# Down weights split once and streamed from DRAM, with Y blocks on one engine and loads and gathers in another order

### Which function is being tuned?

```
x: (64, 32, 512) f32
y  = causal_conv(x * mask, K) + D * x * mask, masked again   # K from a state-space model, per channel h
x  = x + (silu(y @ Wgate.T) * (y @ Wup.T)) @ Wdown.T         # 512 -> 1376 -> 512
xa = x @ weight[adapter_id[b]].T                             # one of 8 adapters per batch row
x  = x + sum over e of onehot_top1(xa @ route) * (xa @ A_e.T) @ B_e
```

### Which lines change?

The raw down weights are loaded once, split during the first gate/up stage, and the pairs of halves are written to a DRAM tensor, from which all 44 steps load both halves at once (512 KB) into four slots; slots 1 to 3 lie in regions that gate/up uses. Y blocks of the second pair of tiles are formed and split by DVE alone, as are the last quarter of the first pair's. Weight blocks 0 and 1 are loaded and split ahead of the convolution. Adapter 7's weight is loaded before the first Toeplitz load, and its product still follows the convolution; its copy moves into the first gate/up block. The last 12 of the 16 convolution pairs become a TensorE loop of three rounds. A third buffer for gathers is added, and gathers, logits, routing, the loads of x and some products of gate/up change their places.

```diff
+        ds = [sb("ds0", [P, 2, L], F32R, r_ds), sb("ds1", [P, 2, L], F32R, r_wlo + 7168),
+              sb("ds2", [P, 2, L], F32R, r_st), sb("ds3", [P, 2, L], F32R, r_st + 4096)]
+        mb2 = sb("mb2", [P, GB, C, Z], F32, r_uy + 24576)
+        ds_dram = nc.dram_tensor("ds_dram", [F, P, 2 * L], F32)
...
+        def ds_at(m):
+            d, j = divmod(m, 2 * F)
+            return j % 4, 16 * (d * (6 if j % 4 < 2 else 5) + j // 4 + 1)
...                                                        # group_mb
-                return mb0, mb0_in, 64 * (g + 3)
+                return [mb0, mb2][g % 2], [mb0_in, mb2_in][g % 2], 64 * (g // 2 + [3, 1][g % 2])
...                                                        # SP
+            load_we(7)
             sp.wait_ge(k_out, 32)
...
+            def store_wd(f):
+                sp.wait_ge(wdlo_done, f + 1)
+                sp.dma_start(ds_dram[f], wd_pair[:, :, :].rearrange("p i d -> p (i d)").bitcast(F32)).then_inc(ds_out, 16)
+
+            def load_ds(m):
+                d, j = divmod(m, 2 * F)
+                if j == 0 and d:
+                    left_step(sp, 2 * F - 1)
+                if j == 1:
+                    sp.wait_ge(p3_done, d * F + F - 1)
+                if j in (2, 3):
+                    sp.wait_ge(wlo_done, part_count(d, F - 1, PART_D))
+                if j >= 4:
+                    left_step(sp, m - 4)
+                if m < F:
+                    sp.wait_ge(ds_out, 16 * (m + 1))
+                slot, _ = ds_at(m)
+                sp.dma_start(ds[slot][:, :, :].rearrange("p i d -> p (i d)").bitcast(F32), ds_dram[m % F]).then_inc(ds_in[slot], 16)
...
-            for pair in range(4):
-                load_toep(pair)
+            load_toep(0)
+            load_toep(1)
+            load_w(0, 0)
+            load_toep(2)
+            load_toep(3)
             load_u(1)
+            load_w(0, 1)
...
-            for m in range(2, 2 * F):
-                load_wd(m)
-                if m == F + 1:
+            for m in range(4, 2 * F):
+                load_ds(m)
+                if m == 2 * F - 3:
+                    load_w(1, 0)
+                if m == 2 * F - 2:
+                    load_w(1, 1)
+                if m == F + 7:
                     sp.wait_ge(ylo_done, Y1_ALL)
-                    sp.wait_ge(ylo_pool, 2 * len(Y_POOL))
                     load_x(1)
...                                                        # dve_split_step, act_split_step
-            dve.wait_ge(dshi_done, m + 1)
-            dve.tensor_tensor(ds_lo[s][:, :], wd_raw[:, s, :], ds_hi[s][:, :].bitcast(F32), ALU.subtract).then_inc(dslo_done, 1)
-            act.wait_ge(wd_in[s], 16 * (m // 2 + 1))
-            act.activation(ds_hi[s][:, :], wd_raw[:, s, :], ACT.Copy).then_inc(dshi_done, 1)
...                                                        # dve_down
-                if t == 0 and f >= 3:
-                    dve_split_y(dve, 1, (f - 3) // 4, (f - 3) % 4)
+                if t == 0:
+                    for i in range((f - 2) * 16 // 9, (f - 1) * 16 // 9):
+                        dve_y1(dve, i)
+                if t == 1 and f in (3, 5, 6, 7):
+                    for i in ((16, 17), None, (18, 19), (20,), (21,))[f - 3]:
+                        dve_y1(dve, i)
...                                                        # POOL
-            for g in range(1, G):
-                gather(2, g)
-            for g in range(G - 1):
-                gather(3, g)
-            pool.wait_ge(h_o_done, 2 * F)
-            gather(3, G - 1)
+            gather(2, 1)
+            for m, t, g in ((3, 2, 2), (6, 2, 3), (F + 1, 3, 0), (F + 3, 3, 1), (F + 5, 3, 2), (F + 7, 3, 3)):
+                if (t, g) == (3, G - 1):
+                    pool.wait_ge(h_o_done, 2 * F)
+                left_step(pool, 2 * F + m)
+                gather(t, g)
...                                                        # PE, gate/up
-                if d and 2 <= f < 6:
-                    pe_logits(pe, 1, f - 2)
+                if d and f in (2, 3, 5, 6):
+                    pe_logits(pe, 1, (0, 1, None, 2, 3)[f - 2])
...                                                        # PE, convolution
-            for pair in range(PAIRS):
-                s = pair % 4
...
+                                         uy[:, :, bass.ds(pair * 2 + k, 1), 0:C - i, :].rearrange("p d o c b -> p d (o c b)"),
...
+            for s in range(4):
+                conv(s, s, True)
+            with pe.Fori(1, PAIRS // 4) as i:
+                pe.wait_ge(ut_in, i * 16 + 16)
+                for s in range(4):
+                    conv(i * 4 + s, s, False)
             aw(7)
```

More of the change, by code:

```diff
@@ L190, in build @@
         x1_in = [sem(f"x1_in{i}") for i in range(2)]
-        mb0_in, mb1_in = sem("mb0_in"), sem("mb1_in")
+        mb0_in, mb1_in, mb2_in = sem("mb0_in"), sem("mb1_in"), sem("mb2_in")
+        ds_out, ds_in = sem("ds_out"), [sem(f"ds_in{i}") for i in range(4)]
         mby_in = [sem(f"mby_in{i}") for i in range(6)]
         out_done, last_out = sem("out_done"), sem("last_out")
-        k_out, aw_out = sem("k_out"), [sem(f"aw_out{i}") for i in range(4)]
+        k_out, aw_out, aw_out_late = sem("k_out"), [sem(f"aw_out{i}") for i in range(4)], sem("aw_out_late")
         s_step = sem("s_step")
@@ L372, in _ @@
                     load_u(pair // 4 + 1)
[L373 to L377, removed]
             sp.dma_start(b2_raw[:, :], b2).then_inc(b2_in, 16)
+            load_w(0, 2)
+            load_w(0, 3)
             sp.wait_ge(conv_done, PAIRS)
-            load_x(0)
-            for f in range(2, F):
-                load_w(0, f)
             load_wd(0)
             load_wd(1)
-            load_w(1, 0)
-            load_w(1, 1)
-            for m in range(2, 2 * F):
-                load_wd(m)
-                if m == F + 1:
+            sp.wait_ge(aw_copied, E)
+            sp.dma_start(aw_dram[:, 4 * C * Z:E * C * Z], aw_sb[:, :, :, :].rearrange("p e c z -> p (e c z)")).then_inc(aw_out_late, 16)
+            for f in range(F):
+                if f == F - 1:
+                    load_ds(0)
+                    load_ds(2)
+                    load_ds(3)
+                store_wd(f)
+                if f + 2 < F:
+                    load_wd(f + 2)
+                if f + 4 < F:
+                    load_w(0, f + 4)
+            load_ds(1)
+            sp.wait_ge(ds_out, 16 * F)
+            load_x(0)
+            for m in range(4, 2 * F):
[5 more added lines that the diff above has]
+                if m == F + 7:
                     sp.wait_ge(ylo_done, Y1_ALL)
-                    sp.wait_ge(ylo_pool, 2 * len(Y_POOL))
                     load_x(1)
             load_w(1, 2)
+            load_w(1, 3)
             store(0)
-            load_w(1, 3)
-            sp.wait_ge(out_done, 16 * C)
-            load_x(2)
             for f in range(4, F):
                 load_w(1, f)
-            load_wd(2 * F)
-            load_wd(2 * F + 1)
+                if f == 6:
+                    sp.wait_ge(out_done, 16 * C)
+                    load_x(2)
+            load_ds(2 * F)
+            load_ds(2 * F + 2)
+            load_ds(2 * F + 3)
+            load_ds(2 * F + 1)
             store(1)
@@ L404, in _ @@
             load_x(3)
-            for m in range(2 * F + 2, NT * F):
-                load_wd(m)
+            for m in range(2 * F + 4, NT * F):
+                load_ds(m)
             store(2)
@@ L504, in dve_split_y, with dve_t, dve_split_wd @@
                               ALU.subtract).then_inc(ylo_done, 1)
+        def dve_t(dve, d, q, block):
+            heads, n = y_heads(d, q), 16 * d + 4 * q
+            left, right, after = {Y_T1: (y_raw(d, None, heads), y_raw(d, Y_B11, heads), 0), Y_T2: (y_raw(d, Y_B22, heads), t_at(d, Y_T1), 1),
+                                  Y_T3: (y_raw(d, Y_B22, heads), y_raw(d, None, heads), 0), Y_T4: (y_raw(d, Y_B21, heads), t_at(d, Y_T2), 2)}[block]
+            if after:
+                dve.wait_ge(t_done, n + after)
+            dve.tensor_tensor(t_at(d, block), left, right, ALU.subtract).then_inc(t_done, 1)
+        def dve_split_wd(dve, f):
+            dve.wait_ge(wdhi_done, f + 1)
+            dve.tensor_tensor(wd_pair[:, 1, :], wd_raw[:, f % 2, :], wd_pair[:, 0, :].bitcast(F32), ALU.subtract).then_inc(wdlo_done, 1)
         def dve_split_step(dve, m):
@@ L548, in dve_gate_up @@
                 n, b = d * F + f, 2 * d * F
+                ahead = f < F - 1 and (d or f)
                 if d and f == 0:
@@ L556, in dve_gate_up @@
                     dve_odd_up(dve, n - 1, f - 1)
-                if f < F - 1:
+                if f == F:
+                    dve_even_gate(dve, n - 1, f - 1)
+                if ahead:
                     dve_split_w(dve, d, f + 1, PART_A)
+                if f >= 1:
+                    dve_even_h(dve, n - 1, f - 1)
                 if f == F:
                     dve_split_step(dve, b + 1)
-                if f >= 1:
```

(146 more changed lines are left out.)

153 lines of the change are left out of this document (65 added, 88 removed).

### What did one profiled run look like?

One profiled execution on the slowest core, in us unless ns is written; L12 is line 12 of the kernel. 1 busy time (PEld: TensorE's weight loads), 2 busy tenths in 40 slices (PEclk: granted clock), 3 DMA queues, 4 the chain that ended last, 5 costly groups with the idle time before them and its releaser, 6 DMA issues.

```text
span 483.3 us, 7711 instructions
## 1 busy us (share of the span) xinstructions
PE 449.2 (93%) x2766; PEld 380.3 (79%) x2766; DVE 298.7 (62%) x534; ACT 197.9 (41%) x358; POOL 145.8 (30%) x189
## 2 busy tenths in 40 slices
PE   8998999899999999969899995998999999979995
PEld 7988899688888887747677884777888877779994
DVE  7941559667566655798845854454656464466665
ACT  1420234655545443763233453343545343344510
POOL 2110245762432240285431327142332014410000
PEclk9999999999999999998999998899999999989999
DMA  8969994612111221522484254341135139952222
GB/s 254 410 224 372 372 354 160 203 44 89 43 45 50 81 88 26 185 69 81 157 262 116 88 197 157 99 150 39 74 114 178 62 92 322 319 199 84 70 88 88
DMA packets 31512, 73.81 MB, mean 153 GB/s; under 512 B 3796, under 2 KB 8180, under 8 KB 30708
## 3 DMA queue, kind: packets, MB, share of 16 engines
q1 hardware_dynamic: 25204, 53.27, 32.1%
q0 software_dynamic: 5120, 17.83, 11.7%
q10 hardware_dynamic: 1152, 2.23, 1.2%
HBM read 66.81 MB, written 6.50 MB: 152 GB/s over the span
## 4 chain that ended last, share of the span: by engine, by line
PE 63%; DVE 14%; DMA 12%; issue 4%; ACT 2%; POOL 2%; POOLq 1%; SPq 0%; ACTq 0%; DVEq 0%
PE bk L1149 13%; PE bk L1150 12%; PE bk L1151 12%; PE bk L1349 8%; PE bk L1237 5%; DMA wd_raw<-wd 4%; PE bk L1238 4%; PE bk L1239 4%; PE bk L1079 3%; DMA mb<-aw_dram 3%; DVE ds_lo L510 2%; DMA stage<-wgu 2%; DVE hs_lo L516 2%; DVE y_lo L503 1%; DVE small L645 1%
## 5 line engine op out<-in xcount | busy, mean ns | idle before, releaser
L1149 PE MATMUL bk<-y_hi,w_hi 128*128 128x512 f32 x308 | 121.4, 394 | 3.1 <-ACT both_sb L876 1.6
L1150 PE MATMUL bk<-y_lo,w_hi 128*128 128x512 f32 x308 | 120.4, 391 | 0.0
L1151 PE MATMUL bk<-y_hi,w_lo 128*128 128x512 f32 x308 | 120.2, 390 | 0.0
L1237 PE MATMUL bk<-hs_hi,ds_hi 128*128 128x512 f32 (+1 forms) x220 | 79.5, 361 | 10.6 <-DVE hs_lo L516 9.4
L1238 PE MATMUL bk<-hs_lo,ds_hi 128*128 128x512 f32 (+1 forms) x220 | 77.8, 354 | 0.0
L1239 PE MATMUL bk<-hs_hi,ds_lo 128*128 128x512 f32 (+1 forms) x220 | 77.6, 353 | 0.0
L1149 PEld LDWEIGHTS bk<-y_hi,w_hi 128*128 128x128 f32 x308 | 58.1, 189 | 17.2 <-issue 5.4
L1151 PEld LDWEIGHTS bk<-y_hi,w_lo 128*128 128x128 f32 x308 | 58.1, 189 | 12.3
L1150 PEld LDWEIGHTS bk<-y_lo,w_hi 128*128 128x128 f32 x308 | 58.1, 189 | 11.7
L510 DVE TENSOR_TENSOR ds_lo<-wd_raw,ds_hi 128x512 fp32r<-128x512 f32 x44 | 35.5, 806 | 47.7 <-ACT ds_hi L862 47.7
L498 DVE TENSOR_TENSOR w_lo<-stage,w_hi 128x512 fp32r<-128x512 f32 (+1 forms) x44 | 29.4, 667 | 54.4 <-ACT w_hi L845 54.2
(11 more groups left out here) (115 smaller groups left out, 620.2 us busy)
## 6 DMA issues: line engine op xcount, KB each, us to landing
stage<-wgu SPq DMA_DIRECT2D x22, 512.0 KB, 3.3
wd_raw<-wd SPq DMA_DIRECT2D x44, 256.0 KB, 2.8
mb<-aw_dram POOLq DMA_DIRECT2D x40, 272.0 KB, 3.7
toep<-k_dram SPq DMA_DIRECT2D x16, 512.0 KB, 6.4
mby<-aw_dram POOLq DMA_DIRECT2D x24, 272.0 KB, 4.2
we_sb<-we SPq DMA_DIRECT2D x6, 1024.0 KB, 9.6
uy<-ut SPq DMA_DIRECT2D x4, 1024.0 KB, 9.1
x<-xt SPq DMA_DIRECT2D x4, 1024.0 KB, 5.3
```

Source lines behind the costliest of these rows:

```text
L1149: pe.matmul(bank[:, :], w_hi[:, f % 2, w, rows], y_hi[:, y, c, :], start=(start and c == 0), stop=False, skip_group_check=True)
L1150: pe.matmul(bank[:, :], w_hi[:, f % 2, w, rows], y_lo[:, y, c, :], start=False, stop=False, skip_group_check=True)
L1151: last = pe.matmul(bank[:, :], w_lo[:, f % 2, w, rows], y_hi[:, y, c, :], start=False, stop=(c == 1), skip_group_check=True)
L1237: pe.matmul(sums_, ds_hi[s][:, d], hs_hi[s][:, tok], start=start, stop=False, skip_group_check=True)
```

### What were the times without the change?

| | |
|---|---|
| median of 3 runs | 483.76 us (482.74 to 486.09) |
| profiled execution | 485.18 us, span 483.3 us, mean granted TensorE clock 0.986 |
| TensorE products | 449.2 us busy, 93% of the span |
| VectorE / ScalarE / GpSimd | 298.7 (62%) / 197.9 (41%) / 145.8 us (30%) |
| chain of waits, by engine | PE 63%, DVE 14%, DMA 12%, issue 4%, ACT 2%, POOL 2% |
| DMA traffic | HBM read 66.81 MB, written 6.50 MB, 152 GB/s over the span |

### What happened to the run time?

New time over old: 0.9586, so faster.

| | before | changed |
|---|---|---|
| median of 4 runs | 484.65 us (482.74 to 486.09) | 464.15 us (462.86 to 466.81) |
| profiled execution, its span | 485.18 us, 483.3 us | 462.86 us, 461.2 us |
| mean granted TensorE clock | 0.986 | 0.993 |
| TensorE / VectorE / ScalarE / GpSimd busy | 449.2 / 298.7 / 197.9 / 145.8 us | 443.3 / 277.0 / 179.3 / 119.5 us |
| DMA traffic | 73.81 MB | 93.98 MB |

The ratio is 0.9586, 95% interval 0.9528 to 0.9644: 4.1% faster.

What follows compares the result with a forecast made beforehand. TensorE was taken to bound the kernel nearly everywhere, leaving only its gaps and slower-clock stretches to win. Sum: 483.8 - 5 - 8 - 2 + 2 + 2 = 472.8 us; predicted 473 us, range 463 to 485.

Steps and rivals of the forecast that it cites:

- the three counted gains: Savings forecast for TensorE: 5 us at 204 to 229 us, 8 us at 280 to 330, 2 us at 388 to 426.
- Tile 0's down product: 204 to 229 us: TensorE waits for VectorE's low half of h; gap plus clock 5.1 + 1.4 us, counted 5 saved.
- The second gate/up stage: 280 to 330 us: TensorE waits for gathered adapters; a third buffer and earlier gathers should save 8 us.
- Tile 2's down product: 388 to 426 us: 2.3 us gap, down weights and six gathers compete; spreading gathers against doubled loads, counted 2 us saved.
- The weight splits in the first gate/up stage: First gate/up stage: the splits fit under it because TensorE fills it; no cost counted.
- Tile 1's last steps: Down product: load queue waits for the last Y block before the loads of these steps; estimated 2 us lost.
- The prologue and the convolution: Before the convolution adapter 7 and two weight loads share DMA with Toeplitz loads; last twelve pairs become a loop; 2 us lost.
- The way to the other side: Convolution loop: address arithmetic outlasts the products; 96 products take 14.62 us, doubled would give 487 us; chance of slower 0.13.

### Why was the prediction right in direction and in which steps it missed?

The forecast was 473 us, in 463 to 485; measured were 464.15 us, ratio 0.9586 (0.9528 to 0.9644). The gains are about twice what it counted, and one loss is three times its estimate. That the time still lies 1 us inside the range is in part luck: the three counted gains came to 27.0 us and not 15, and the larger loss took back 4.9 of that.

The main cause of the measured gain is that the two down products and the second gate/up stage no longer wait for elementwise work and transfers made just in time: tile 0's down product went from 48.3 to 38.2 us, tile 2's from 45.6 to 38.7, the second gate/up from 126.4 to 116.3.

- Tile 0's down product, counted as 5 us for VectorE's late low halves, gave 10.1. The mechanism was right: VectorE, slowed from 0.68 to about 1.77 us an operation beside GpSimd, was late with the low half of h. Two things were missed. The sum looked at 25 us, 204 to 229, where the stage was 48, from 190 on; over all of it 6.9 us were gaps, and TensorE's own products took 3.2 us longer than in the changed kernel, at a granted clock of 0.96. And the two removed parts are not two prices: with GpSimd's share of Y put back alone the stage took 1.4 us more, with a weight split per step put back alone 0.3 us more, with both 7.6 us more. Either removal alone would have won most of that. With both put back the stage was still 2.5 us short of the old; about 1.9 of these lie where GpSimd formed the next gate/up weights' sums beside VectorE, whose operations took 1.12 to 1.21 us there before and about 0.7 with GpSimd at rest.
- The second gate/up stage, counted as 8 us for gathers, gave 10.1. With the old buffer and order of gathers the stage took 6.0 us more, so the new buffer and order are 6.0 of it. Of the other 4.1 us, 2.9 were also waits for gathers, 7.3 us in the kernel before and 4.4 with the old buffer and order in the changed one; which of the other moves shortened them was not tried.
- Tile 2's down product, counted as 2 us for spreading the gathers, gave 6.8, and by another mechanism. With all gathers crowded together again it took only 0.3 us more, at 382 GB/s. With the same crowd and each weight requested one step later it took 44.3 us, and with a weight split put back into every step about 1.1 us more. So it is the head start of the loads that keeps the stage short: now four slots are filled ahead, and loads that land in 7.1 us are in time. Before, a load was released by the split two steps earlier, and a turn of load and split took 6.1 to 6.65 us for two steps that need 5.4; that this loop was the old limit is read from the chain of waits, as no run put the old loads back. The sum also read only up to 426 us, at a clock of 1.00: from 427 to the end of the stage the clock was 0.85, which it did not count.
- The weight splits in the first gate/up stage are free, as forecast; that stage even became 2.7 us shorter, 1.5 of them a gap near its start that is gone, which the sum left out.
- Tile 1's last steps, estimated at 2 us more because the load queue waits for the last Y block, took 6.9 us more. That wait is in the trace, 7.1 us of the queue's time, but moving it and the load of x behind the weights brought only 1.0 us and no change of the kernel's time, 464.15 us. The step that failed is this term: Y's wait is not the only thing that holds the queue, and the DMA's load was not priced. The change also put the loads of the next gate/up weights ahead of the last two down weights. With x moved behind, the queue stood 11.9 us at the first of them, the down weight behind it was issued some 10 us after its slot was free, and TensorE waited 3.7 us for it; its clock then fell to 0.63 over 4.6 us. Four groups of gathers, x and the doubled weights kept the DMA at 389 to 420 GB/s around that gap, and this weight took 6.15 us to land where the quickest took 3.4. How the rest of the loss divides between the order of the queue and the load on the DMA stays open: no run moved the gate/up loads or took bytes away.
- The prologue and the convolution, counted as 2 us more, took 1.3 more. The way to the other side, a convolution loop bound by address arithmetic, did not show: from the first Toeplitz product to gate/up it took 44.91 us against 44.15 before, with a clock of 0.96 against 1.00. It was also priced too low: the 96 products at 14.62 us are six pairs' worth, while the loop's twelve pairs have 192, so a doubling would have cost about 29 us.

### What carries over to other kernels?

When two engines' work together exceeds the time of a step, either of the two moves may win nearly everything, as here (1.4 and 0.3 us alone, 7.6 together): price them as one, from the busy time of the slowed engine over the whole stage, not as two savings. A load that a computation on the last load has to release is limited by its round trip, however much bandwidth is free; here requesting prepared data four steps ahead hid 7 us of landing even with the DMA 96% busy, and three steps ahead did not. In a queue that issues loads in order, look at what every load waits for: here one that waited 11.9 us for its buffer held back another whose slot had long been free, and moving one obstacle did not show what the next one costs.

### What did the runs show of the hardware?

- TensorE's clock fell without any long pause. In the kernel before the granted clock was 0.76 on average from 217.5 to 224.5 us, although TensorE was busy all that time: until about 221 us its products start 0.43 us apart, after that 0.23, the lower and the higher of its two levels (1.2 and 2.4 GHz). In the 13.5 us ahead of it TensorE had worked 9.6, and its longest wait was 2.1 us. So this stage, a little late at several steps, paid twice.

```profile
204.00:209.50 5.50, 3.73 (x18) 2.79 (x16) 5.50 (x5) 3.86 (x7) 4.72 (x3) 1.00 0.30 76
209.50:217.50 8.00, 5.89 (x25) 4.37 (x25) 8.00 (x7) 4.41 (x8) 6.67 (x4) 1.00 0.23 66
217.50:224.50 7.00, 7.00 (x24) 5.59 (x25) 5.05 (x7) 2.29 (x5) 2.04 (x2) 0.76 0.15 56
```

- The DMA of this core moved 382 GB/s over 39 us, and up to 420 GB/s over 4 us.
- VectorE and GpSimd, each subtracting 128x512 tiles from SBUF, took about 1.75 us an operation on VectorE and 1.4 to 1.7 on GpSimd, where VectorE alone needs 0.68.
